# Slot weights gathered one tile sooner, held outputs scaled three tiles sooner, and the first token copy moved ahead

### What does this kernel compute?

```python
def _L0_ffn_ref(x, Wr, Wg, Wu, Wd):          # x: normalised tokens, 8 x 128 x 128
    xt = x.reshape(T, Dd)                     # T = 1024
    scores = softmax(einsum('td,ed->te', xt, Wr))
    k_scores, k_ids = top_k(scores, 2)
    k_w = k_scores / (k_scores.sum(axis=-1, keepdims=True) + eps)
    combine = sum(one_hot(k_ids, E) * k_w[..., None], axis=1)
    g = einsum('td,efd->etf', xt, Wg)         # 8 experts, 512 wide
    u = einsum('td,efd->etf', xt, Wu)
    h = relu(g) * u
    out_e = einsum('etf,edf->etd', h, Wd)
    out = einsum('te,etd->td', combine, out_e)
...
x = x + _L0_xattn_ref(_layernorm(x), ctx_2048, ...)
x = x + _L0_ffn_ref(_layernorm(x), ...)
```

### What does the change do?

The 16 small matmuls that gather the slot weights follow gate and up 8 in place of gate and up 9, and VectorE sums them one tile sooner, in turn with `late_slots`, which follows one tile after it in place of two ahead. `PLAIN` falls from 11 to 9: outputs 0 to 8 are copied unscaled, and their scaling starts behind the copy of output 8, where outputs 0 to 10 were scaled from behind output 11 on. VectorE's copy of the first tile's tokens stands ahead of the sums that give the slot numbers.

```diff
--- before.py
+++ after.py
@@ -35,7 +35,7 @@
 DIRECT = 2
 
 LATE = 3
-PLAIN = 11
+PLAIN = 9
 PARTS = 3
 MORE = T // P - 1
 RING = 4
@@ -541,8 +541,8 @@
                 if j + 1 < NT:
                     relu(j + 1)
                 copy_y(j)
-                if PLAIN <= j < PLAIN + (PLAIN + 1) // 2:
-                    for i in range(2 * (j - PLAIN), min(2 * (j - PLAIN) + 2, PLAIN)):
+                if PLAIN - 1 <= j < PLAIN - 1 + (PLAIN + 1) // 2:
+                    for i in range(2 * (j - PLAIN + 1), min(2 * (j - PLAIN + 1) + 2, PLAIN)):
                         weigh_plain(i)
             ov = out.rearrange("s (b d) -> s b d", b=B)
             for i in range(1, 4, 2):
@@ -712,6 +712,7 @@
             at = step(nc.vector.tensor_tensor(
                 place_k[:].rearrange("p k b e -> p k (b e)"), sel[:].rearrange("p k b e -> p k (b e)"),
                 place[:].rearrange("p (a b) e -> p a (b e)", a=1).to_broadcast([P, TOP, B * E]), ALU.mult))
+            copy_tokt(0)
             dve.wait_ge(dve_step, past_at)
             with nc.allow_low_precision(reason="whole numbers below 2**4, summed in float32"):
                 nc.vector.reduce_sum(expert_of[:], past[:], AX_X).then_inc(expert_ready, 1)
@@ -720,7 +721,6 @@
                 chain(nc.vector.reduce_sum(slot[:], place_k[:].rearrange("p k b e -> p (k b) e"), AX_X))
             nc.vector.tensor_scalar(slot_row[:], slot[:], P - 1, None, ALU.bitwise_and)
             at = step(nc.vector.tensor_scalar(slot_tile[:], slot[:], 7, None, ALU.arith_shift_right))
-            copy_tokt(0)
             dve.wait_ge(dve_step, at)
             nc.vector.tensor_tensor(
                 in_tile[:], con[:, C_TILE:C_TILE + NT].rearrange("p (a j) -> p a j", a=1).to_broadcast([P, KB, NT]),
@@ -826,10 +826,10 @@
                     split_mid()
                 if j == 6:
                     split_low()
-                if j == 7:
+                if j == 8:
+                    sum_parts()
+                if j == 9:
                     late_slots()
-                if j == 9:
-                    sum_parts()
                 if 10 <= j < 10 + LATE:
                     match_tokens(j - 10)
                 if NT - LATE <= j < NT - 1:
@@ -1074,7 +1074,7 @@
             for j in range(NT):
                 if j + 1 < NT:
                     gate_up(j + 1)
-                if j == 8:
+                if j == 7:
                     weigh_slots()
                 if j == NT - 1:
                     add_late(0)
```

### What does the profiler show before the change?

One profiled execution on the slowest core, in us unless ns is written; L12 is line 12 of the kernel. 1 busy time (PEld: TensorE's weight loads), 2 busy tenths in 40 slices (PEclk: granted clock), 3 DMA queues, 4 the chain that ended last, 5 costly groups with the idle time before them and its releaser, 6 DMA issues.

```text
span 109.9 us, 2560 instructions
## 1 busy us (share of the span) xinstructions
PE 93.6 (85%) x844; PEld 88.5 (81%) x844; DVE 57.5 (52%) x175; ACT 43.4 (40%) x125; POOL 59.2 (54%) x74
## 2 busy tenths in 40 slices
PE   0559999988699699999999999999999999969230
PEld 0438897656698499999998999999999999969120
DVE  5668679889974133575663235553333333430681
ACT  3277813069972023333332333555554333421100
POOL 7559900491515777777777200177766777760010
PEclk9999999999999999999999999999999999999995
DMA  3885799806151718799999788666766610016405
GB/s 73 268 342 92 280 419 419 328 0 147 71 186 18 248 55 269 210 380 296 327 328 261 206 106 276 215 222 221 275 240 226 222 54 26 28 38 233 155 0 191
DMA packets 7941, 21.84 MB, mean 199 GB/s; under 512 B 1542, under 2 KB 2442, under 8 KB 7801
## 3 DMA queue, kind: packets, MB, share of 16 engines
q1 hardware_dynamic: 6009, 18.72, 48.0%
q0 software_dynamic: 1344, 2.50, 10.8%
q10 hardware_dynamic: 576, 0.46, 1.3%
HBM read 18.53 MB, written 3.41 MB: 200 GB/s over the span
## 4 chain that ended last, share of the span: by engine, by line
PE 45%; issue 13%; POOL 13%; DVE 13%; DMA 10%; ACT 1%; POOLq 1%; SPq 0%; DVEq 0%; ACTq 0%
POOL y_d L427 13%; PE ps_g L1000 10%; PE ps_u L1009 10%; PE ps_out L1025 8%; DMA y_back<-y_d 5%; DMA tok<-tok_d,get_at 3%; PE ps_g L896 3%; DMA y_d<-y_sb,put_at 2%; PE ps_x L935 2%; PE ps_x L863 2%; PE ps_x L983 2%; PE ps_x L919 2%; PE ps_out L987 1%; DVE pick_slot L686 1%; PE ps_u L877 1%
## 5 line engine op out<-in xcount | busy, mean ns | idle before, releaser
L427 POOL DMA_INDIRECT y_d<-y_sb,put_at x20 | 20.1, 1005 | 16.0 <-ACT y_sb L537 10.2
L418 POOL DMA_INDIRECT tok<-tok_d,get_at x21 | 21.4, 1018 | 9.4 <-issue 6.1
L1000 PE MATMUL ps_g<-tok_t,w_ring 128*128 128x128 f32 x184 | 24.6, 277 | 1.5 <-DVE tok_t L672 1.4
L1025 PE MATMUL ps_out<-wd_all,hid_t 128*128 (+1 forms) x184 | 24.5, 276 | 0.7 <-ACT y_sb L519 0.5
L1009 PE MATMUL ps_u<-tok_t,w_ring 128*128 128x128 f32 x184 | 24.3, 275 | 0.0
L1000 PEld LDWEIGHTS ps_g<-tok_t,w_ring 128*128 128x128 f32 x184 | 22.4, 192 | 1.9 <-DVE tok_t L672 1.8
L672 DVE COPY tok_t<-ps_out 128x128 f32<-128x128 f32 x21 | 6.1, 291 | 33.6 <-PE ps_out L987 33.6
L1025 PEld LDWEIGHTS ps_out<-wd_all,hid_t 128*128 128x128 f32 x184 | 22.4, 192 | 1.0 <-DVE hid_t L749 0.6
L1009 PEld LDWEIGHTS ps_u<-tok_t,w_ring 128*128 128x128 f32 x184 | 22.4, 192 | 0.0
L498 ACT ACTIVATE relu_g<-ps_g 128x512 f32<-128x512 f32 x23 | 13.7, 596 | 13.6 <-PE ps_g L1000 13.5
L749 DVE TENSOR_TENSOR hid_t<-relu_g,ps_u 128x512 f32<-128x512 f32 x23 | 15.6, 678 | 2.9 <-PE ps_u L1009 2.9
(11 more groups left out here) (153 smaller groups left out, 122.7 us busy)
## 6 DMA issues: line engine op xcount, KB each, us to landing
w_ring<-w_gate_up SPq DMA_DIRECT2D x23, 512.0 KB, 6.0
wd_all<-w_down SPq DMA_DIRECT2D x1, 2048.0 KB, 7.8
ctx_sb<-ctx_rows SPq DMA_DIRECT2D x2, 512.0 KB, 5.0
y_d<-zeros SPq DMA_DIRECT2D x4, 256.0 KB, 5.7
y_back<-y_d SPq DMA_DIRECT2D x2, 512.0 KB, 4.5
x_sb<-x_rows SPq DMA_DIRECT2D x2, 256.0 KB, 5.8
tok_d<-xr SPq DMA_DIRECT2D x2, 256.0 KB, 3.0
tok<-tok_d,get_at POOLq DMA_INDIRECT x21, 5.8
```

The source lines that it names most:

```text
L418: nc.gpsimd.indirect_dma_start(out=tok[:, j, :], out_offset=None, in_=tok_d, in_offset=bass.IndirectOffsetOnAxis(ap=get_at[:, j:j + 1], ax ...
L427: nc.gpsimd.indirect_dma_start(out=y_d, out_offset=bass.IndirectOffsetOnAxis(ap=put_at[:, j:j + 1], axis=0), in_=y_sb[:, j, :], in_offset= ...
L1000: last = nc.tensor.matmul(ps_g[j % 2][:, c * P:(c + 1) * P], w_ring[:, j % RING, c * P:(c + 1) * P], tok_t[:, j % 3, :], start=True, stop= ...
L1025: last = nc.tensor.matmul(ps_out[1][:, 0:D], hid_t[:, j % 2, c * P:(c + 1) * P], wd[:, c * D:(c + 1) * D], start=(c == 0), stop=(c == FC - 1))
```

### How long did it take before?

| What | Value |
|---|---|
| Time, median of 3 runs | 111.48 us (110.4 to 111.69) |
| The profiled execution's own time | 111.59 us |
| Its span in the profile | 109.9 us |
| Mean granted TensorE clock, of full speed | 0.986 |
| TensorE matmuls busy | 93.6 us (85% of the span) |
| VectorE busy | 57.5 us (52%) |
| ScalarE busy | 43.4 us (40%) |
| GpSimd busy | 59.2 us (54%) |
| 20 scatters on GpSimd (L427) | 20.1 us busy, 16.0 us idle before them |
| 21 gathers on GpSimd (L418) | 21.4 us busy, 9.4 us idle before them |
| Chain of waits that ended last, by engine | PE 45%, issue 13%, POOL 13%, DVE 13%, DMA 10% |
| The chain by line, largest | POOL y_d L427 13%, PE ps_g L1000 10%, PE ps_u L1009 10% |

### What was predicted before the run?

The prediction took the kernel to be bound, where the change acts, by GpSimd's backlog of scatters. It summed 3.4 us from the scatters and 0.5 us from the token copy to 3.9 us: 111.5 to 107.6 us, range 106.6 to 109.2.

### Did it help?

Faster: a run takes 3.7% less time than it did.

Over five executions of each, the changed kernel took 107.0 us (106.49 to 107.81) and the kernel before 111.48 us. The ratio is 0.9626, with a 95% interval from 0.9551 to 0.9701: 3.0 to 4.5% faster. The profiled execution took 107.81 us, with a span of 106.1 us against 109.9.

The account below looks back on a forecast made before the run.

Parts of the forecast that it names:

- The first scatter moves from 70.9 to about 62.5, and the last from 96.4 to 92.9.: GpSimd's scatters: scaling starts three tiles of 2.79 us sooner, so the last scatter starts 3.5 us sooner.
- Twenty scatters at a pace of 1.29 us, so the queue empties.: GpSimd's queue: scatters through by 88.3, ahead of output 19 at 92.04; the last starts about 0.9 us after its output.
- 3.4 of the 3.5 us reach the end: the read back and the sums shift with the last scatter, and TensorE's late sums keep up.: Kernel's tail: the 0.86 us wait goes, late sums finish around 102.7 with VectorE's sums, against 106.1 before.
- The token copy is worth 0.5 us.: VectorE's early part: copy near 27.4, before 27.96; gate and up 0 about 0.6 us sooner, 0.5 counted because of row masks.
- The new place of the 16 small matmuls costs and gives nothing.: TensorE's stream: no term in the forecast's sum, which said only that the change removes no work.

### Why was the prediction right, and where its terms were off?

The main cause is the backlog of scatters on GpSimd. Before, the twentieth scatter started 4.70 us after the copy of its output started, since the first could only begin at 70.91, behind a scaling that started three tiles later; after, it starts 1.14 us behind it. That is 3.56 of the 4.72 us that the profiled execution wins behind its unchanged first part. With everything but the earlier token copy the kernel took 106.4 us; with the token copy alone 111.17 us (ratio 0.9968, interval 0.991 to 1.0026), and with the slot weights' new order alone 111.34 us (1.0008, 0.995 to 1.0066), both beside 111.51 us before and both with the 4.70 us unchanged. What is left is the earlier start of the scaling, with fewer outputs held. With the new order of the weights, a start behind output 8, 9, 10 and 11 took 107.0, 106.72, 108.46 and 111.34 us (the last one without the early token copy).

- *The first scatter moves from 70.9 to about 62.5, and the last from 96.4 to 92.9.* Measured: 62.52 and 92.89. Both figures are this exact partly by luck, as untouched work at the start ran 0.92 us later in that execution and 0.84 us gained on TensorE's stream made up for it. The distance is what bears the step: the forecast had 3.5 us, measured 3.56.
- *Twenty scatters at a pace of 1.29 us, so the queue empties.* It does empty, from 84.5 us on. The pace until then was 1.37 us (62.52 to 83.05 in 15 steps), a miss that costs nothing, as there was room. How much room was measured: a start one tile later still empties the queue and took 106.72 us; one two tiles later doesn't, and took 108.46 us.
- *3.4 of the 3.5 us reach the end: the read back and the sums shift with the last scatter, and TensorE's late sums keep up.* The late sums did: the 0.86 us wait ahead of them vanished, and they ended at 102.45 us beside the sums on VectorE. The read back did more than shift. Its slower half landed 4.8 us after its issue in place of 5.6, and from the scatter to the first late sum it took 0.29 us less. With the 3.56 that is 3.85 us for the forecast's 3.4.
- *The token copy is worth 0.5 us.* This term was over-sized. From the product that VectorE makes just ahead of the slot sums to the start of gate and up 2, the four kernels with the early copy took 10.42 to 10.77 us and the four without it 10.83 to 11.08 (means 10.64 and 10.93): about 0.3 us, 0.38 between the kernels before and after. In the times it isn't resolved: 106.4 us without it and 107.0 us with it.
- *The new place of the 16 small matmuls costs and gives nothing.* The forecast's sum left this term out, and here it missed 0.46 us of TensorE's stream. In the kernel before, the matmuls stretched their tile from 2.79 to 3.82 us; in the new place to 3.36. With only the load of tile 8's expert index, and the wait for the expert numbers ahead of it, put before them in the kernel before, the tile took 3.37 us. So 0.45 of the 1.03 us came from where that first load of an index from memory stood, right behind the 16 short matmuls, and the other 0.58 stay wherever these stand. That longer work ahead of the load hides it is argued, not shown. In the times of the kernel with the new order alone the 0.46 us isn't resolved.

The forecast counted 3.9 us; the profiled execution won 4.72 us behind its unchanged first part, and the medians of the times, 111.48 and 107.0 us, differ by 4.5. The term for the scatter itself was right, the one for the copy 0.1 to 0.2 us too large, and two were short, by 0.46 and about 0.45 us.

Whether the new order of the slot weights is needed for the main gain was not tried. In the kernel before, their sum was done at 63.91 us, before ScalarE was through with output 9 (64.06), and a start of the scaling behind output 9 was enough (106.72 us). So the old order might have done as well, but for its 0.46 us.

### What carries over to other kernels?

When one engine works off a queue that another holds back, look at how far the last entry starts behind the moment its data is ready; that lag is what an earlier start can win, and a start any earlier than what just empties the queue wins nothing measurable (here 9 or 10 held outputs took 107.0 and 106.72 us, while 11 with a start one tile later still took 108.46). Start-to-start distances between marks inside the trace compare two kernels better than absolute times, since here the first mark, with nothing but untouched work before it, started anywhere from 26.14 to 28.07 us in the eight profiled executions. Look also at what stands right ahead of a load of an index into an engine's register: behind 16 short matmuls it cost 0.45 us, and ahead of them nothing that shows.

### What did the runs show of the hardware?

The read back of the results took longer when the last scatters had run back to back. From issue to landing, the slower half took 5.6 to 5.8 us in the five kernels that still had a backlog at the last scatter (the kernel before, the token copy alone, the slot weights alone, the scaling behind output 10, the expert index loaded ahead of the 16 matmuls), and 4.5 to 4.8 us in the three whose queue emptied (the change, the change without the token copy, the scaling behind output 9). The faster half took 3.4 to 5.0 us in the five and 3.7 to 3.9 in the three. From the start of the last scatter to the end of the span it was 13.47 to 14.39 us in the five and 12.98 to 13.21 in the three. In all of them the read back was issued only when every scatter had landed. That is one profiled execution for each kernel; it accounts for much of what the scaling behind output 10 lost beyond its later scatter. What in the memory or the transfers causes it was not tried and stays open.

In the changed kernel a scatter on an idle GpSimd starts about 0.77 us after the copy that it waits for has ended (92.12 to 92.89), while in a backlog one follows the other after 0.30 us. So an empty queue isn't free: of the 4.70 us between copy and scatter 1.14 stay.
